# A seventh piece of the factors' sum added on VectorE instead of by accumulating DMA, and new orders on the engines

### What does this kernel compute?

```python
n = layernorm(x)
a, b = tanh(n @ Wa.T + ba), tanh(n @ Wb.T + bb)              # (B, T, S)
x = x + n + scan(h -> a_t * h + b_t) @ Wout.T + bout         # over the tokens
q, k = ctx @ Wq.T + bq, ctx @ Wk.T + bk                      # (B, T, E)
x = x + layernorm(x) @ softmax(q @ k.T).T                    # over the 1024 columns
n = layernorm(x)
x = x + n + einsum('btd,rde->bte', n, factors) / sqrt(8) + bias   # factors: (8, 1024, 1024)
```

### What was edited?

Piece (0, 3) is now loaded plainly and added on VectorE, so that only (1, 0) accumulates by DMA; there are 49 staged terms and 7 accumulating DMAs where there were 42 and 14. Staging buffers, PSUM banks and the order of calls on GpSimd, ScalarE, VectorE and TensorE are set anew; what each call does is unchanged.

```diff
-BY_DMA = [(0, 3), (1, 0)]
-ORDER_BY_DMA = [BY_DMA[i] for i in (0, 1, 0, 1, 0, 1, 0, 1, 0, 1, 0, 1, 0, 1)]
+BY_DMA = [(1, 0)]
+ORDER_BY_DMA = [BY_DMA[i] for i in (0, 0, 0, 0, 0, 0, 0)]
...
-STAGE_OF = [7, 8, 9, 10, 11, 5, 6, 7, 8, 9, 10, 11, 5, 4, 6, 7, 0, 1, 8, 9, 10, 11, 5, 4, 2, 3, 6, 7, 0, 1, 8, 9, 10,
-            11, 5, 4, 2, 3, 6, 7, 0, 1]
+STAGE_OF = [7, 8, 9, 10, 11, 5, 6, 7, 8, 9, 10, 11, 5, 6, 7, 8, 9, 4, 10, 11, 5, 6, 0, 1, 7, 8, 9, 4, 10, 11, 2, 3, 5,
+            6, 0, 1, 7, 8, 9, 4, 10, 11, 2, 3, 5, 6, 0, 1, 7]
...
 # GpSimd
-            deviation(7), add_factors(8), mean(0), add_factors(1), mean(1), deviation(8), mean(2), mean(3)
-            deviation(9), add_factors(3), deviation(10), deviation(11), add_factors(2), mean(4), deviation(12)
+            deviation(7), add_factors(6), mean(0), deviation(8), mean(1), mean(2), add_factors(1), mean(3)
+            deviation(9), deviation(10), deviation(11), mean(4), deviation(12), mean(5), add_bias(0), deviation(13)
...
 # TensorE
-            turn_xn1(3), energies(0), energies(1), gates(0, 0, 0), turn_xn1(4), gates(0, 1, 1), spread_largest(0)
-            turn_xn1(5), gates(0, 2, 2), turn_xn1(6), gates(0, 3, 3), turn_xn1(7), energies(2), turn_probs(0)
-            turn_probs(1), gates(1, 0, 1), energies(3), gates(1, 2, 2), turn_probs(2), gates(1, 3, 3), energies(4)
-            turn_probs(3), energies(5), energies(6), mixer(0), mixer(1), mixer(2), mixer(3), turn_probs(4)
+            energies(0), energies(1), energies(2), turn_xn1(3), gates(0, 0, 1), spread_largest(0), turn_xn1(4)
+            gates(0, 2, 2), turn_xn1(5), gates(0, 3, 3), turn_xn1(6), turn_xn1(7), turn_probs(0), energies(3)
+            energies(4), gates(1, 0, 1), turn_probs(1), gates(1, 2, 3), turn_probs(2), turn_probs(3), energies(5)
+            energies(6), mixer(0), mixer(1), mixer(2), mixer(3), energies(7), turn_xn2(0), turn_probs(4)
...
-            turn_xn3(1), attend(3, 0, 1, 1), ffn(0, 0, 0, 0), attend(3, 0, 2, 2), ffn(0, 0, 1, 1), attend(3, 0, 3, 3)
...
+            attend(3, 0, 0, 1), spread_largest(2), attend(3, 0, 2, 3), attend(3, 1, 0, 0), ffn(0, 0, 0, 0)
...
-            turn_xn3(3), ffn(2, 0, 2, 3), ffn(3, 0, 0, 3), ffn(0, 1, 0, 1), ffn(1, 1, 0, 0), spread_largest(3)
+            ffn(2, 0, 1, 3), ffn(3, 0, 0, 1), spread_largest(3), ffn(3, 0, 2, 3), ffn(0, 1, 0, 1), ffn(1, 1, 0, 1)
```

More of the change, by code:

```diff
@@ L58, in group_of @@
     return g
[L66 to L73, removed]
-BY_DMA = [(0, 3), (1, 0)]
-ORDER_BY_DMA = [BY_DMA[i] for i in (0, 1, 0, 1, 0, 1, 0, 1, 0, 1, 0, 1, 0, 1)]
+BANKS = ("Q0 X0 X1 E1 X5 X7 E4 E6 P5 P7 Y3 Z0 Z2 Z3".split(),
+         "Q0 X0 X1 E1 X5 X7 E4 E6 P5 P7 Y3 Z0 Z2 Z3".split(),
+         "Q1 E0 X4 X6 E3 P2 M2 Y0 A10 A11 A21".split(),
+         "Q1 E0 X4 X6 E3 P2 M2 Y0 A00 A01 A20 A30".split(),
+         "X2 E2 E5 M0 M1 E7 Y1 Y2 Z1 F20 S3 F01 F21 F02 F22 F33".split(),
+         "X2 E2 G1 E5 M0 M1 E7 Y1 Y2 Z1 F10 F30 F11 F31 F12 F32".split(),
+         "X3 S0 P0 P1 P3 M3 P4 P6 F00".split(),
+         "X3 G0 P0 P1 P3 M3 P4 P6 S1 S2 A31".split())
+BY_DMA = [(1, 0)]
+ORDER_BY_DMA = [BY_DMA[i] for i in (0, 0, 0, 0, 0, 0, 0)]
 BY_VECTOR = [(h, a, r) for h in range(F_HALVES) for a in range(F_PIECES) if (h, a) not in BY_DMA for r in range(1, R)]
-STAGE_OF = [7, 8, 9, 10, 11, 5, 6, 7, 8, 9, 10, 11, 5, 4, 6, 7, 0, 1, 8, 9, 10, 11, 5, 4, 2, 3, 6, 7, 0, 1, 8, 9, 10,
-            11, 5, 4, 2, 3, 6, 7, 0, 1]
+STAGE_OF = [7, 8, 9, 10, 11, 5, 6, 7, 8, 9, 10, 11, 5, 6, 7, 8, 9, 4, 10, 11, 5, 6, 0, 1, 7, 8, 9, 4, 10, 11, 2, 3, 5,
+            6, 0, 1, 7, 8, 9, 4, 10, 11, 2, 3, 5, 6, 0, 1, 7]
 ATTENDS = [(0, 0), (1, 0), (0, 1), (1, 1), (2, 0), (2, 1), (3, 0), (3, 1)]
@@ L343, in _ @@
             deviation(0), deviation(1), deviation(2), deviation(3), deviation(4), deviation(5), deviation(6)
-            deviation(7), add_factors(8), mean(0), add_factors(1), mean(1), deviation(8), mean(2), mean(3)
-            deviation(9), add_factors(3), deviation(10), deviation(11), add_factors(2), mean(4), deviation(12)
-            mean(5), add_bias(0), deviation(13), add_bias(1), mean(6), deviation(14), add_bias(2), mean(7)
-            deviation(15), add_bias(3)
+            deviation(7), add_factors(6), mean(0), deviation(8), mean(1), mean(2), add_factors(1), mean(3)
+            deviation(9), deviation(10), deviation(11), mean(4), deviation(12), mean(5), add_bias(0), deviation(13)
+            add_bias(1), mean(6), deviation(14), add_bias(2), mean(7), deviation(15), add_bias(3)
         @block.scalar
@@ L500, in _ @@
             project(0), project(1), normalise_x(0), normalise_x(1), keep_xn1(0), normalise_x(2), project(2)
[L501 to L513, removed]
+            project(3), keep_xn1(1), keep_xn1(2), normalise_x(3), normalise_x(4), normalise_x(5), normalise_x(6)
@@ new lines, in _ @@
+            residual(0), keep_xn1(3), residual(1), normalise_x(7), exponentials(0), residual(2), residual(3)
+            exponentials(1), divide(0), high_mixer(), keep_xn1(4), keep_xn1(5), tanh(0), keep_xn1(6), keep_xn1(7)
+            exponentials(2), high_probs(0), divide(1), factors_max(0, 0), divide(2), high_probs(1), exponentials(3)
+            divide(3), tanh(1), high_probs(2), high_probs(3), exponentials(4), high_states(), exponentials(5)
+            divide(4), divide(5), factors_max(0, 1), square(0), normalise_x1(0), square(1), high_xn2(0)
@@ new lines, in _ @@
+            exponentials(6), normalise_x1(1), high_probs(4), exponentials(7), high_probs(5), divide(6), high_xn2(1)
+            square(2), high_probs(6), square(3), divide(7), normalise_x1(2), high_probs(7), factors_max(0, 2)
+            normalise_x1(3), high_xn2(2), high_xn2(3), square(4), factors_max(0, 3), factors_max(1, 0)
+            normalise_x2(0), square(5), high_factors(0, 0), high_factors(0, 1), high_factors(0, 2), high_xn3(0)
+            normalise_x2(1), high_factors(0, 3), factors_max(1, 1), high_xn3(1), high_factors(1, 0)
@@ L514, in _ @@
+            high_factors(1, 1), square(6), normalise_x2(2), factors_max(1, 2), square(7), high_xn3(2), normalise_x2(3)
+            high_xn3(3), factors_max(1, 3), high_factors(1, 2), high_factors(1, 3)
         @block.vector
@@ L682, in _ @@
             xn1_statistics(0), xn1_statistics(1), xn1_statistics(2), xn1_statistics(3), xn1_statistics(4)
[L683 to L696, removed]
@@ L697, in _ @@
-            add_staged(4), result(3, 0), largest_spread(3), result(0, 1), scale(3), result(1, 1), low_factors(1, 2)
-            result(2, 1), low_factors(1, 3), result(3, 1), result(0, 2), result(1, 2), result(2, 2), last_result(0)
-            last_result(1)
+            xn1_statistics(5), xn1_statistics(6), xn1_statistics(7), mixer_max(), energy_max(0), energy_max(1)
+            energy_max(2), add_staged(1), largest_spread(0), inverse(0), add_staged(1), scale(0), add_staged(1)
+            inverse(1), add_staged(2), low_mixer(), scan(0), add_staged(2), inverse(2), energy_max(3), energy_max(4)
@@ new lines, in _ @@
+            low_probs(0), add_staged(3), low_probs(1), inverse(3), add_staged(2), scan(1), energy_max(5), inverse(4)
+            add_staged(1), low_states(), energy_max(6), inverse(5), add_staged(1), first_result(0), low_probs(2)
+            low_probs(3), first_result(1), first_result(2), first_result(3), energy_max(7), add_staged(1), low_xn2(0)
+            add_staged(1), inverse(6), add_staged(1), low_probs(4), inverse(7), add_staged(1), low_probs(5)
+            low_xn2(1), add_staged(1), low_probs(6), attended(0, 0), add_staged(3), low_probs(7), add_staged(1)
@@ new lines, in _ @@
+            attended(1, 0), low_xn2(2), add_staged(1), low_xn2(3), add_staged(2), attended(0, 1), add_staged(4)
+            largest_spread(1), attended(1, 1), add_staged(1), scale(1), add_staged(2), low_factors(0, 0)
+            add_staged(1), attended(2, 0), add_staged(2), low_factors(0, 1), low_factors(0, 2), largest_spread(2)
+            low_factors(0, 3), add_staged(1), scale(2), low_xn3(0), low_xn3(1), add_staged(1), attended(2, 1)
+            attended(3, 0), add_staged(1), low_factors(1, 0), add_staged(1), low_factors(1, 1), add_staged(1)
@@ L700, in _ @@
+            attended(3, 1), add_staged(2), result(0, 0), add_staged(2), low_xn3(2), add_staged(1), result(1, 0)
+            add_staged(2), low_xn3(3), add_staged(1), result(2, 0), largest_spread(3), scale(3), result(3, 0)
+            low_factors(1, 2), low_factors(1, 3), result(0, 1), result(1, 1), result(2, 1), result(3, 1), result(0, 2)
+            result(1, 2), result(2, 2), last_result(0), last_result(1)
             assert len(added) == len(BY_VECTOR)
@@ L845, in _ @@
-            attend(3, 1, 0, 0), ffn(0, 0, 2, 2), attend(3, 1, 1, 1), ffn(0, 0, 3, 3), ffn(1, 0, 0, 0)
-            spread_largest(2), attend(3, 1, 2, 2), turn_xn3(2), attend(3, 1, 3, 3), ffn(1, 0, 1, 3), ffn(2, 0, 0, 1)
-            turn_xn3(3), ffn(2, 0, 2, 3), ffn(3, 0, 0, 3), ffn(0, 1, 0, 1), ffn(1, 1, 0, 0), spread_largest(3)
```

(16 more changed lines are left out.)

### Where does the old version spend its time?

The page is one execution under the profiler, slowest core; times in us unless marked ns, Lnnn a source line. Parts: engine busy times, 40 slices in busy tenths (PEclk is TensorE's granted clock), DMA queues, the critical chain, the costliest instruction groups (busy, mean ns, idle before and its releaser), DMA issues.

```text
span 186.1 us, 2670 instructions; the slowest of 8 cores (182.5 to 186.1 us)
## 1 busy us (share of the span) xinstructions
PE 169.2 (91%) x722; PEld 88.2 (47%) x722; DVE 132.6 (71%) x193; ACT 101.9 (55%) x122; POOL 42.6 (23%) x77
## 2 busy tenths in 40 slices
PE   6799699749699999939999999999999999999992
PEld 6244374344364553415755545445445454444452
DVE  1003829876785979998984798689999999958332
ACT  0005697698699987689887224957153652024000
POOL 1000424530111111461262027121251340000000
PEclk9998889966999888985899999999998889999999
DMA  4999999999999999999999999999999945110023
GB/s 98 247 260 334 290 326 367 323 315 269 316 273 300 287 303 289 291 267 291 261 306 306 286 331 294 331 240 335 216 343 300 246 132 113 56 60 0 0 113 115
DMA packets 14398, 45.72 MB, mean 246 GB/s; under 512 B 1728, under 2 KB 2496, under 8 KB 14384
## 3 DMA queue, kind: packets, MB, share of 16 engines
q1 hardware_dynamic: 11792, 36.12, 58.3%
q0 software_dynamic: 2592, 9.44, 26.2%
HBM read 43.45 MB, written 2.10 MB: 245 GB/s over the span
## 4 chain that ended last, share of the span: by engine, by line
PE 46%; DMA 28%; DVE 8%; issue 6%; SPq 6%; POOL 2%; ACT 2%; DVEq 0%; POOLq 0%; ACTq 0%
PE ps L721 40%; DMA f_sum<-f_in 20%; DMA rows<-x_in 8%; PE ps L715 6%; DVE f_sum L607 3%; DVE stats L525 3%; SPq L248 2%; SPq L252 1%; SPq L247 1%; DVE pt_lo L551 1%; POOL rstd L312 1%; ACT woutT L485 1%; POOL shift L320 1%; ACT turned_a L467 1%; ACT pt_hi L423 1%
## 5 line engine op out<-in xcount | busy, mean ns | idle before, releaser
L721 PE MATMUL ps<-pt_hi,turned_b 128*128 128x512 f16 x128 | 41.8, 390 | 0.1
L607 DVE TENSOR_TENSOR f_sum<-f_sum,stage 128x1024 f32<-128x1024 f32 x21 | 25.6, 1220 | 0.9 <-issue 0.3
L721 PE MATMUL ps<-pt_lo,turned_b 128*128 128x512 f16 x64 | 25.0, 390 | 0.0
L721 PE MATMUL ps<-f_first,turned_a 128*128 128x512 f16 x96 | 23.5, 401 | 0.0
L334 POOL DMA_DIRECT2D f_sum<-f_in x14 | 12.5, 911 | 40.2 <-DMA f_sum<-f_in 38.6
L721 PE MATMUL ps<-f_sum,turned_a 128*128 128x512 f16 (+1 forms) x108 | 21.1, 355 | 0.0
L721 PEld LDWEIGHTS ps<-pt_hi,turned_b 128*128 128x128 f16 x128 | 12.8, 100 | 15.3 <-issue 2.6
L312 POOL TENSOR_TENSOR rstd<-spread,minus_half 128x1 f32<-128x1 f32 x16 | 11.8, 738 | 27.4 <-DVE spread L532 26.2
L715 PE MATMUL ps<-ident,front 128*128 128x128 f32 x96 | 14.1, 299 | 3.7 <-ACT front L363 3.5
L773 PE MATMUL ps<-turned_a,wabT 128*128 128x512 f32 x32 | 17.4, 677 | 0.0
L731 PE MATMUL ps<-turned_b,wqkT 128*128 128x512 f32 x32 | 15.9, 648 | 1.3 <-DMA turned_b<-ctx_in 1.3
(11 more groups left out here) (88 smaller groups left out, 250.4 us busy)
## 6 DMA issues: line engine op xcount, KB each, us to landing
stage<-f_in SPq DMA_DIRECT2D x21, 512.0 KB, 13.5
f_sum<-f_in POOLq DMA_DIRECT2D x14, 512.0 KB, 9.3
f_sum<-f_in SPq DMA_DIRECT2D x8, 512.0 KB, 17.5
front<-f_in SPq DMA_DIRECT2D x8, 512.0 KB, 14.6
turned_b<-ctx_in SPq DMA_DIRECT2D x8, 256.0 KB, 6.3
front<-x_in SPq DMA_DIRECT2D x4, 512.0 KB, 10.5
rows<-x_in SPq DMA_DIRECT2D x4, 512.0 KB, 16.1
probs<-f_in SPq DMA_DIRECT2D x4, 512.0 KB, 15.0
```

The source lines that it names most:

```text
L607: V.tensor_tensor(f_piece(h, a), f_piece(h, a), staged(n), ALU.add)\
L721: done = mm(ps, stationary(a), moving(b), start=first and n == 0, stop=last and n == 2)
```

### What were the times without the change?

| | before |
|---|---|
| time, median of 3 (lowest to highest) | 188.08 us (187.99 to 203.08) |
| the profiled execution: its time, its span | 187.57 us, 186.1 us on core 2, the slowest |
| busy: TensorE, VectorE, ScalarE, GpSimd | 169.2, 132.6, 101.9, 42.6 us |
| chain that ended last: TensorE, DMA, VectorE | 46%, 28%, 8% of the span |
| of it DMA f_sum<-f_in | 20% of the span |
| accumulating DMAs (f_sum<-f_in, GpSimd's queue) | 14 of 512 KB, 9.3 us from issue to landing |
| plain loads of terms (stage<-f_in, SyncE's queue) | 21 of 512 KB, 13.5 us from issue to landing |

### What was predicted before the run?

TensorE was taken to bound the kernel from about 84 us on; DMA savings and VectorE's adds would not reach the end directly, so 188.1 - 3.3 us of TensorE idle time = 184.8 us, range 181.2 to 188.9 us.

### Did it help?

New time over old: 1.1632, so slower.

| | before | after |
|---|---|---|
| time, median of 4 | 188.04 us (187.27 to 203.08) | 218.65 us (217.65 to 219.02) |
| ratio, 95% interval | | 1.1632 (1.1574 to 1.169) |
| profiled execution: time, span | 187.57, 186.1 us | 219.02, 217.5 us |
| busy: TensorE, VectorE, ScalarE, GpSimd | 169.2, 132.6, 101.9, 42.6 us | 187.5, 141.1, 102.5, 43.2 us |

The change makes the kernel 16% slower in these runs. One sentence is needed to read the 218.65 us: a core runs an execution of either kernel at a mean TensorE clock of 0.91 and more or at about 0.82, and in the four executions of the changed kernel 26 of 32 cores had 0.81 to 0.835 (spans of 209 to 218 us) and six 0.92 to 0.95 (200 to 201 us), while the kernel before had at least 0.915 on all cores of its profiled execution.

What follows compares the result with a forecast made beforehand.

Steps and rivals of the forecast that it cites:

- the lone transfer: On GpSimd's list, a lone accumulating DMA lands in 6 to 7 us, so the second layer norm starts 3 to 6 us earlier.
- the second norm stood behind four DMA turns: On GpSimd's list, the second layer norm stood behind four turns of about 9.3 us, now behind five of one piece.
- The rival that came true: Lone DMA turns stay 9.3 us, five end some 9 us later, TensorE runs dry: about 195 us; slower by over 2%: 0.13.
- The saved DMA time: Taking 3.67 MB off the software queue saves the DMA engines 4.3% of the span, 8 us, not reaching the end directly.
- VectorE's adds: Seven more adds of 1.22 us, 8.5 us, should fit VectorE's idle time if their terms land earlier.
- TensorE's early idle time: TensorE's new order puts energies into idle time at 20 to 40 us; about a third of 9.6 us gained, 3.3 us.

### Why was the prediction wrong?

I forecast 184.8 us with a range up to 188.9 us; the time is 218.65 us.

**The main cause, outright.** GpSimd issues the accumulating DMAs of the factors' sum and also computes the means of the second layer norm, in the order written. The change put six DMAs of one and the same piece ahead of the first mean, each waiting for the one before. They held the mean until 90.3 us, where it had run at 75.2 us; VectorE's result for it was there at 78.2 us, so 12.1 of the 15.1 us are the wait for the DMAs. TensorE, VectorE and ScalarE ran dry. With GpSimd's list alone reordered, four DMAs ahead of the mean, the changed kernel took 189.55 us, 1.0102 (1.0002 to 1.0203) times the kernel before; with twelve DMAs ahead of the mean in the old kernel, and nothing else changed, that took 201.94 us, 1.0753 times. Six DMAs ahead instead of four, with 32 matmuls of no use in TensorE's pause, took 204.02 us on the same chip as the 189.55 us. On cores of like clock the whole change costs 15 us: 198.8 against 183.6 us, and 214.2 against 199.2 us.

**The step that failed first: the lone transfer.** I put a lone accumulating DMA at 6 to 7 us from its issue to its landing (a turn), with no row for it; the nearest row said 9.3 us, and no run shows 6 to 7 us with the DMA engines full. Four of the five turns took 10.2, 10.3, 10.5 and 11.6 us with the DMA engines full, the fifth 7.25 us as they slackened; the median of all seven is 10.2 us, against 9.3 us with two in flight. Of the turns that began ahead of 75 us, all four took 9.5 to 11.8 us in each of six traces with one piece; with two pieces the median was 9.3 us in the kernel before and 8.9 us in the one with twelve DMAs ahead of the mean. So a turn did not shrink when it had its queue to itself: two pieces in flight gave eight DMAs in the time that one piece gave four. The Trainium skill, "DMA: Bandwidth & Descriptors", section "Anatomy of one DMA — SWDGE (gpsimd) path", fits 2.0 us plus bytes over 436 GB/s; an estimate by it is 3.2 us for 512 KB. The seven transfers of the changed kernel took 6.1 to 11.6 us, none was that fast, and the measurement decides.

**The same step, read the wrong way: nothing stood to be won there.** I said that the second norm stood behind four DMA turns, because the chain of waits showed four. But the first mean had waited 3.87 us for VectorE's result, not for a DMA. The fourth turn landed at 76.0 us, after that mean, and held only the DMA issue between the first and the second mean, by 1.1 us. Even a quick transfer could have won about 1 us, where I counted on 3 to 6 (and by my own figures five turns of 6 to 7 us against four of 9.3 us make 2 to 7). The row that tells this is the mean's own, with what ended the idle time before it.

**The rival that came true, and its size.** I named this outcome, turns that stay at 9.3 us, as the strongest way to the other side, at 195 us, and left it outside the range. Its mechanism is what happened, but its price of 7 us was less than half of the 15 us: five turns ended at 88.8 us, 12.8 us and not 9 us later than four had, and the first mean, which had not waited for the fourth turn before, ran 15.1 us later. It also had no term for the clock.

**The clock, the other 15 us of the 31.** In the profiled execution of the changed kernel TensorE was at 0.81, between its levels of 1.2 and 2.4 GHz, from 104 us to 200 us, though busy throughout; in the kernel before it was at 1.00 from 92 to 136 us, just as busy, as this window of it shows:

```profile
100.00:120.00 20.00, 19.80 (x102) 9.91 (x101) 14.58 (x19) 9.02 (x14) 5.89 (x7) 1.00 1.03 313
```

I first took this for a consequence of the pause. The runs speak against it: with the pause filled by 32 matmuls the changed kernel took 217.68 us, unfilled 217.55 us on the same chip, and a core that waited 10.5 us went on at 1.00 where one that waited 7.8 us went on at 0.81. The low clock meets the kernel before as well, which took 201.19 us on that chip, so that the change cost 16.4 us there. Over all runs on it 54 of 72 cores of the changed kernel had the low clock and 28 of 104 of the kernel before. Why it meets the changed kernel more often stays open, and so does whether the four-DMA order would have it less: that kernel ran only on a chip where no core of any kernel was under 0.89.

**The saved DMA time.** I expected the DMA engines to save 8 us. In the kernel with four DMAs ahead of the mean, which has no such pause, the two queues' packets took (65.0% + 16.9%) of 187.9 us = 153.9 us against (58.3% + 26.2%) of 186.1 us = 157.3 us: 3.4 us, since each MB took longer on both queues, 3.07 instead of 3.00 us on the plain one and 5.5 instead of 5.2 us on the accumulating one. That it would not reach the end directly was forecast.

**VectorE's adds and TensorE's early idle time.** The 8.5 us of adds fit, or nearly: VectorE's busy time rose from 132.6 to 140.0 us in that same kernel, which ended 2.0 us later (0 to 3.8 us). But the 3.3 us that I took from TensorE's idle time did not come. Energies moved forward to 27 us only moved the gap: TensorE idled 6.7 us from 20 to 40 us in that kernel, 5.1 us before, since it then waited for ScalarE's copies, 6.0 us in one piece.

### What carries over to other kernels?

Before a wait is added to an engine's list, list what stands behind it, and multiply the number of serial turns by the landing time measured under the load of that stretch, not by one that you hope for. A transfer chain in the chain of waits is worth something only if the instruction that the next engine needs waited for it; read in that instruction's own row what ended its wait. And before a time is explained by the clock, compare cores of equal clock, on one chip.

### What did the runs show of the hardware?

The two cores of a pair (0 and 1, 2 and 3, and so on) had the same level of mean clock in every execution, and pairs could differ within one execution: 0.83 on cores 0 and 1, 0.94 on cores 2 and 3. The low clock cost 15.4 to 15.6 us in the kernel before and in the changed one, filled or not.
